# A quarter of the experts' gate products on GpSimd, with a copy of the gate in SBUF

**Trace summary.** The page is one execution under the profiler, slowest core; times in us unless marked ns, Lnnn a source line. Parts: engine busy times, 40 slices in busy tenths (PEclk is TensorE's granted clock), DMA queues, the critical chain, the costliest instruction groups (busy, mean ns, idle before and its releaser), DMA issues.

```text
span 1773.3 us, 16013 instructions
## 1 busy us (share of the span) xinstructions
PE 1329.7 (75%) x5036; PEld 688.3 (39%) x5036; DVE 1363.4 (77%) x2466; ACT 1010.2 (57%) x1376; POOL 686.7 (39%) x434
## 2 busy tenths in 40 slices
PE   2289678857887878897888788797878788676533
PEld 1233332334225622473235522482236423551133
DVE  2544879897998799878988799869987899419911
ACT  3434746485657557675648566665758564455312
POOL 2001036622672257243662357224743355243311
PEclk9689859976999788995998699987999699877756
DMA  7000000000000100010000100010000000010001
GB/s 198 12 0 1 12 1 1 1 11 24 0 1 11 36 1 24 1 47 1 24 1 12 36 11 14 8 40 1 24 1 28 8 24 1 22 50 12 12 23 36
DMA packets 53333, 34.11 MB, mean 19 GB/s; under 512 B 7145, under 2 KB 50072, under 8 KB 53248
## 3 DMA queue, kind: packets, MB, share of 16 engines
q1 hardware_dynamic: 49152, 25.05, 5.0%
q0 software_dynamic: 4096, 8.05, 1.5%
HBM read 20.32 MB, written 13.11 MB: 19 GB/s over the span
## 4 chain that ended last, share of the span: by engine, by line
PE 31%; issue 25%; DVE 22%; ACT 18%; POOL 2%; DMA 1%; DVEq 0%; SPq 0%; POOLq 0%; ACTq 0%
PE PS L1215 8%; PE PS L1236 6%; DVE bst L837 3%; DVE hidden L993 3%; DVE wide L927 3%; PE PS L1413 2%; PE PS L1245 2%; PE PS L1199 2%; PE PS L1405 2%; PE PS L1373 2%; PE PS L1223 2%; ACT wide L726 2%; ACT wide L727 2%; ACT wide L736 2%; ACT wide L734 1%
## 5 line engine op out<-in xcount | busy, mean ns | idle before, releaser
L927 DVE TENSOR_TENSOR_SCAN wide<-wide,PS 128x1024 f32<-128x1024 f32 x256 | 583.9, 2281 | 12.0 <-ACT wide L645 9.6
L527 POOL TENSOR_TENSOR XS<-XS,wide 128x1024 f32<-128x1024 f32 x226 | 451.4, 1998 | 358.1 <-DVE clear_of L944 354.8
L1215 PE MATMUL PS<-XT,w1b_s 128*128 128x512 f32 x512 | 325.8, 723 | 0.0
L645 ACT ACTIVATE wide<-DT,nega 128x1024 f32<-128x1024 f32 x256 | 290.0, 1139 | 28.8 <-DVE wide L927 27.7
L674 ACT ACTIVATE hidden<-PS,b_s 128x512 f32<-128x512 f32 x256 | 174.7, 683 | 205.4 <-DVE hidden L993 133.7
L1236 PE MATMUL PS<-hidden,w2b_s 128*128 128x512 f32 x512 | 274.2, 623 | 3.9 <-DVE hidden L993 3.9
L993 DVE TENSOR_TENSOR hidden<-hidden,PS 128x512 f32<-128x512 f32 x256 | 168.7, 665 | 51.7 <-PE PS L1223 49.3
L1236 PEld LDWEIGHTS PS<-hidden,w2b_s 128*128 128x128 f32 x512 | 98.9, 199 | 135.7 <-issue 115.0
L1245 PE MATMUL PS<-bs3T,sel_bs 48*128 48x512 bf16 x512 | 112.4, 442 | 49.7 <-DVE wide L927 38.9
L1223 PE MATMUL PS<-g3T,sel_gate 24*128 24x512 bf16 x128 | 52.4, 409 | 87.6 <-DVE hidden L993 80.8
L1215 PEld LDWEIGHTS PS<-XT,w1b_s 128*128 128x128 f32 x512 | 87.1, 209 | 76.5 <-issue 68.7
(11 more groups left out here) (190 smaller groups left out, 2194.3 us busy)
## 6 DMA issues: line engine op xcount, KB each, us to landing
X<-_attn_hidden_states_dram SPq DMA_DIRECT2D x8, 512.0 KB, 4.1
XD<-slot_x SPq DMA_DIRECT2D x8, 512.0 KB, 5.0
slot_y<-Y SPq DMA_DIRECT2D x8, 512.0 KB, 3.2
out_dram<-Y SPq DMA_DIRECT2D x7, 512.0 KB, 3.5
w1d_s<-in_L_ffn_W_dram SPq DMA_DIRECT2D x1, 2048.0 KB
w2d_s<-in_L_ffn_W_dram SPq DMA_DIRECT2D x8, 256.0 KB
w1b_s<-in_L_ffn_W_dram SPq DMA_DIRECT2D x1, 1024.0 KB
w2b_s<-in_L_ffn_W_dram SPq DMA_DIRECT2D x8, 128.0 KB
```

Source lines behind the costliest of these rows:

```text
L527: g.tensor_tensor(out=YX[:, d, :], in0=YX[:, d, :], in1=HS[:, k % N_H, :], op=ALU.add)\
L645: s.activation(dA[:, k % N_A, :], DT[:, d, :], ACT.Exp, scale=nega[:, d, n_:n_ + 1])\
L927: v.tensor_tensor_scan(HS[:, k % N_H, :], dA[:, k % N_A, :], flat(PS[:, bank:bank + 2, :]), 0.0, ALU.mult, ALU.add)\
L1215: m.matmul(PS[:, Z0 + j % 2, :], w1b_s[:, e, f * P:(f + 1) * P], XT1[:, h * CH:(h + 1) * CH], start=True, stop=True).then_inc(sems["z_ps_d ...
```

**Starting point.**

- median of three runs: 1770.59 us (1768.85 to 1770.69)
- the profiled execution: time, span: 1775.79 us, 1773.3 us
- TensorE matmul busy: 1329.7 us, 75% of the span
- VectorE busy: 1363.4 us, 77%
- ScalarE busy: 1010.2 us, 57%
- GpSimd busy: 686.7 us, 39%
- mean granted TensorE clock: 0.843

**Task.**

```python
def _L0_ffn_ref(x, Wr, br, W1, b1, W2, b2):
    logits = xf @ Wr + br
    topk_w, topk_idx = jax.lax.top_k(logits, TOP_K)
    topk_w = jax.nn.softmax(topk_w, axis=-1)
    gate = jnp.sum(jax.nn.one_hot(topk_idx, NUM_EXPERTS, dtype=xf.dtype) * topk_w[..., None], axis=1)
    h = jax.nn.relu(jnp.einsum('th,ehf->etf', xf, W1) + b1[:, None, :])
    y = jnp.einsum('etf,efh->eth', h, W2) + b2[:, None, :]
    out = jnp.einsum('te,eth->th', gate, y)
...
def _L1_attn_ref(x, W_in, conv_w, conv_b, A_log, D, W_x, W_dt, b_dt, W_out):
...
    def step(h, inp):
        dt_t, Bs_t, x_t = inp
        h = h * jnp.exp(-A_exp[None] * dt_t[..., None]) + Bs_t[:, None, :]
        return (h, jnp.sum(h, axis=-1) + D * x_t)
...
```

**Patch.** GpSimd does the product of every step with j % 4 == 3, the second half of each odd expert. For it ScalarE copies the gate of each odd expert from PSUM to a tile `gate_sb`, ahead of the relu of the expert's first half; VectorE's product of that first half reads the same copy. On GpSimd the product of step j stands behind the addition of scan j+1. What waited for one count of products now waits for two, of VectorE and of GpSimd.

```diff
+        gate_sb = sb("gate_sb", [P, CH])
...
-            ("hg_done", NJ), ("oB_acc_done", NJ), ("oT_done", 2), ("oB_ps_done", 2), ("yB_done", 1),
+            ("hg_done", NJ - NJ // 4), ("hg_pool_done", NJ // 4), ("gate_sb_done", NJ // 4), ("oB_acc_done", NJ), ("oT_done", 2), ("oB_ps_done", 2), ("yB_done", 1),
...
+        def by_pool(j):
+
+            return j % 4 == 3
+
+        def need_gated(eng, b, n):
+
+            eng.wait_ge(sems["hg_done"], raised("hg_done", b, n - n // 4))
+            if b or n >= 4:
+                eng.wait_ge(sems["hg_pool_done"], raised("hg_pool_done", b, n // 4))
...
+            def gated(b, j):
+
+                pool.wait_ge(sems["gate_sb_done"], raised("gate_sb_done", b, j // 4 + 1))
+                pool.wait_ge(sems["relu_done"], raised("relu_done", b, j + 1))
+                if j >= 3:
+                    pool.wait_ge(sems["oB_acc_done"], raised("oB_acc_done", b, j - 2))
+                g.tensor_tensor(out=HG[:, j % 3, :], in0=HR[:, j % 2, :], in1=gate_sb[:, :], op=ALU.mult)\
+                    .then_inc(sems["hg_pool_done"], 1)
...
-                    for k in range(LEAD, NK):
-                        if c is not None:
+                    for k in range(LEAD, NK + 2):
+                        if c is not None and k < NK:
                             add_state(c, k, b is None)
+                        if b is not None and by_pool(k - 1):
+                            gated(b, k - 1)
...
                             e, f = j // NFB % E, j % NFB
+                            if by_pool(j + 1):
+                                need_gated(act, b, j - 2)
+                                act.wait_ge(sems["gate_ps_done"], raised("gate_ps_done", b, j // NFB + 1))
+                                s.activation(gate_sb[:, :], PS[:, GATE, :], ACT.Copy).then_inc(sems["gate_sb_done"], 1)
                             act.wait_ge(sems["z_ps_done"], raised("z_ps_done", b, j + 1))
                             if j >= 2:
-                                act.wait_ge(sems["hg_done"], raised("hg_done", b, j - 1))
+                                need_gated(act, b, j - 1)
...
-                        if b is not None:
-                            dve.wait_ge(sems["gate_ps_done"], raised("gate_ps_done", b, j // NFB + 1))
+                        if b is not None and not by_pool(j):
+                            if by_pool(j + 1):
+                                dve.wait_ge(sems["gate_sb_done"], raised("gate_sb_done", b, j // 4 + 1))
+                            else:
+                                dve.wait_ge(sems["gate_ps_done"], raised("gate_ps_done", b, j // NFB + 1))
                             dve.wait_ge(sems["relu_done"], raised("relu_done", b, j + 1))
                             if j >= 3:
                                 dve.wait_ge(sems["oB_acc_done"], raised("oB_acc_done", b, j - 2))
-                            v.tensor_tensor(out=HG[:, j % 3, :], in0=HR[:, j % 2, :], in1=PS[:, GATE, :],
-                                            op=ALU.mult).then_inc(sems["hg_done"], 1)
+                            v.tensor_tensor(out=HG[:, j % 3, :], in0=HR[:, j % 2, :],
+                                            in1=gate_sb[:, :] if by_pool(j + 1) else PS[:, GATE, :], op=ALU.mult).then_inc(sems["hg_done"], 1)
...
                 if j:
-                    pe.wait_ge(sems["hg_done"], raised("hg_done", b, j))
+                    need_gated(pe, b, j)
...
-                pe.wait_ge(sems["hg_done"], raised("hg_done", b, j + 1))
+                need_gated(pe, b, j + 1)
```

**Outcome.** New time over old: 1.0334, so slower.

| | before | after |
|---|---|---|
| median | 1770.59 us | 1828.5 us (1827.44 to 1832.89) |
| ratio | | 1.0334, 95% interval 1.0316 to 1.0352 |
| span of the profiled execution | 1773.3 us | 1826.9 us |
| mean granted TensorE clock | 0.843 | 0.841 |

The change makes the kernel 3.3% slower, 58 us; 1772 us were forecast, in a range up to 1787 us.

The account below looks back on a forecast made before the run. VectorE was taken to bound shared stages' middles, TensorE their low-clock starts and the stage without scans. About 10 us gained in shared stages against 11 us lost without scans gave +1 us: 1772 us, range 1758 to 1787.

Parts of the forecast that it names:

- What bounds each stage: VectorE sets the pace in shared stages' middles (54.83 of 55 us busy), TensorE at their low-clock starts and in the stage without scans.
- The stage without scans: TensorE, without slack there, waits for copy and relu after each odd gate: 8 x 1.4 = 11 us lost.
- The gain of 10 us in the seven shared stages: VectorE loses 8 of 32 products a stage; after low-clock losses and givebacks about 1.5 us a stage, 10 us in all.
- The savings: Each product taken from VectorE in shared stages saves some 0.58 us, at most 8 x 0.58 x 7 = 32 us.
- The giveback of 0.4 us in each clean group: Outside the low clock, relu behind copy ends at 871.3, product started at 870.89: about 0.4 of each 0.58 us returns.
- GpSimd's product was set at 1.0 us: 512 elements take about 1.0 us on GpSimd; with four additions 9.1 us in four steps of at least 2.8 us.
- The way to a slower time: Copy and relu waits also stop TensorE in low-clock parts (14 times 0.8 us), clean parts gain nothing: about 1786 us; slower 0.40.

**Why the prediction was wrong.**

**The main cause.** The kernel became 58 us slower because of where the copy stands and because of the last group of each stage. ScalarE's copy waits for the gate matmul, and it was put ahead of a relu that used to run in just that wait; TensorE's next `up` waits for this relu. With only the order of copy and relu swapped the kernel took 1794.33 us, not 1828.5 (ratio to before 1.0156 against 1.0334), and TensorE's idle time ahead of `up` fell from 63.7 to 11.7 us. Most of that idle time stood where VectorE sets the pace and cost little; in the profiled executions the swap gave back 9.9 us in the stage without scans, 9.5 in the middles of the seven shared stages, 5.5 at their ends and 9.7 between the stages. The last group of each stage has nothing behind it that hides copy, relu and GpSimd's slow product: with that group alone put back the kernel took 1789.19 us (ratio 1.0111). The two overlap, since the last group has a copy too, and since either of them alone takes away the 9 us by which the stretches between the stages had grown; with both undone it took 1771.85 us, ratio 1.0001 (0.9983 to 1.002).

**What bounds each stage: right.** The forecast had VectorE as the limit of a shared stage's middle and TensorE as that of the stage without scans. After the change VectorE was busy for 54.66 of 55 us in such a middle. In the stage without scans TensorE stood for 11.2 us ahead of `up` and `down`, and the stage grew by 12.0 us.

**The stage without scans: right.** Eight waits of 1.4 us, 11 us, were forecast. The trace shows seven waits of 1.32 to 1.35 us ahead of `up` and 1.8 us ahead of `down`, and the stage grew from 66.9 to 78.9 us, 12.0 us. With the copy added to the old kernel and nothing else it grew by 10.6 us, so GpSimd's product has little part in it.

**The gain of 10 us in the seven shared stages: this step failed.** In its place the runs showed a loss of 41 us: 9.9 us in the middles, 21.6 at the ends and 9.1 between the stages. Four of its terms were off.

1. *The end of the stage was left out.* The sum took the eight products of a stage alike. The last two steps have no scan beside them, and TensorE's `down` matmuls there were already back to back. From the last scan to the end of the last `down` a shared stage took 6.1 us before and 9.1 us after (medians of seven), 21.6 us in all. The copy alone, added to the old kernel, made 12.2 us of it. With the last group put back the seven ends came to 43.7 us, against 42.5 us before and 64.1 us after.

2. *The price of reading the gate from SBUF was left out.* VectorE's product with both inputs in SBUF stood still while a GpSimd addition ran: 2.00 us instead of 0.66 us, ending 0.55 us after that addition. This befell six of the 64 such products, which took 0.81 us on average. With the gate read from PSUM instead, they took 0.67 us and the kernel 1817.57 us, about 11 us less than the change. The Trainium skill, SBUF — State Buffer, section "Who interferes with whom", states that a VectorE instruction with two SBUF inputs contends with a GpSimd instruction that reads SBUF, and that the order of issue decides who blocks. The trace agrees: 2.00 us against 0.66 us. It bit hard only where GpSimd was late: a step that held such a product took 4.1 us where GpSimd had just done a layer-norm product of 2.35 us, and 2.8 us at the least where it had not.

3. *The savings were too high.* A step of VectorE without its product took 2.4 us against 2.8 us with it, 0.4 us saved and not 0.58 us. Over the 49 such steps of the seven middles it was 16.0 us, 0.33 us each. The steps with the product of the odd expert's first half took 25.0 us more in exchange. Even with no product read from SBUF the middles were only 6.3 us shorter than before (636.8 against 643.1 us).

4. *The time between the stages was put at nothing.* It grew by 9.1 us. TensorE did the same 406 matmuls there in 74.2 us instead of 70.8 us behind the third shared stage, at a mean granted clock of 0.83 instead of 0.87. What lowered the clock is open; it stayed up with copy and relu swapped, and with the last group put back.

The giveback of 0.4 us in each clean group, forecast for VectorE's product behind copy and relu, was not there in each: VectorE stood ahead of that product in 11 of 49 steps, 18.5 us in all, and before in 6 of 49, 7.1 us. GpSimd's product was set at 1.0 us and took 1.26 us at least, so the work on GpSimd was also under-priced (and four additions of 2.0 us with one product of 1.0 make 9.0 us, not 9.1). In the middle GpSimd has idle time (busy for 41.49 of 55 us), and no run prices this by itself; at the end of a stage it lies on TensorE's way. The Trainium skill, GPSIMD Engine Reference, section 3.1, has 4497 ns for an addition of 2048 elements; a quarter of it is an estimate of 1.12 us for 512, nearer to the 1.27 us measured here (the median of 64) than half of the 2.0 us addition.

**The way to a slower time: right in kind, too small and in the wrong place.** The strongest way to the other side was said to be waits for copy and relu that stop TensorE, with about 1786 us. Waits for copy and relu are the first cause, but not where they were forecast: of the 56 waits ahead of `up` in the seven shared stages only two, of 0.80 us, fell at the low clock (0.5), and the other 54 stood at the full clock, most of them 1.02 us long. The stages' ends, the stretches between them and the stall on SBUF add to it up to 1828.5 us.

**What to carry to other kernels.**

An instruction that waits for another engine costs what stands behind it in its own engine's program, and not its own 0.6 us: place a copy behind the work that could run in its wait. Price the last steps of a stage by themselves, since there each handover lies on the way to the next stage. When a tile moves from PSUM to SBUF, look at who else reads SBUF: an input that was free of GpSimd may not be any more.

**What the runs showed of the hardware.**

A VectorE product of 512 elements with both inputs in SBUF took 0.66 us alone and up to 2.00 us beside GpSimd's additions; with one input in PSUM it never took over 0.69 us. It goes the other way too: GpSimd's product took 1.88 us instead of 1.27 us where VectorE multiplied two SBUF tiles at its start (751.93 to 753.15, GpSimd's from 752.38). On GpSimd the addition that writes over its first input took 1.95 ns per element (1996 ns for 1024), the product of 512 elements 2.5 ns (1.27 us).
